# Masking the attention scores in two pieces of 512 columns in a linear attention and FFN kernel

**Profile.** The page is one execution under the profiler, slowest core; times in us unless marked ns, Lnnn a source line. Parts: engine busy times, 40 slices in busy tenths (PEclk is TensorE's granted clock), DMA queues, the critical chain, the costliest instruction groups (busy, mean ns, idle before and its releaser), DMA issues.

```text
span 3154.8 us, 31481 instructions; the slowest of 8 cores (3132.3 to 3154.8 us)
## 1 busy us (share of the span) xinstructions
PE 2087.2 (66%) x11268; PEld 956.6 (30%) x11268; DVE 1283.6 (41%) x1788; ACT 842.4 (27%) x1194; POOL 64.7 (2%) x126
## 2 busy tenths in 40 slices
PE   0777775666686577656865777567848774776385
PEld 0333332333332333233332333233323332333132
DVE  0555554455324432454244433334334343225314
ACT  0222222224211431153115311521152215222311
POOL 1000000000000000000000000000000000000000
PEclk9888887777889689978896889688968886988598
DMA  9677775000131213121312132321222213220241
GB/s 189 170 207 211 220 214 132 7 7 7 30 99 59 66 31 97 61 67 31 94 57 70 34 82 63 83 64 44 57 84 71 65 36 94 70 57 27 80 127 60
DMA packets 171886, 262.19 MB, mean 83 GB/s; under 512 B 40659, under 2 KB 114387, under 8 KB 169684
## 3 DMA queue, kind: packets, MB, share of 16 engines
q1 hardware_dynamic: 154164, 201.38, 23.0%
q0 software_dynamic: 17568, 58.79, 8.6%
HBM read 251.82 MB, written 33.55 MB: 90 GB/s over the span
## 4 chain that ended last, share of the span: by engine, by line
PE 48%; DVE 19%; DMA 13%; ACT 11%; issue 7%; another core or an unknown queue 2%; SPq 1%; DVEq 0%; ACTq 0%
PE PS L517 14%; PE PS L535 13%; PE PS L329 7%; DMA w1d<-wsl_a 5%; DMA w2d<-wsl_c 5%; PE PS L800 4%; DVE z_sb L546 3%; PE PS L693 3%; DMA out<-out_s 2%; DVE st_m L770 2%; ACT h_fm L475 2%; PE PS L765 2%; DVE r_sb L806 1%; DVE r_s L555 1%
## 5 line engine op out<-in xcount | busy, mean ns | idle before, releaser
L535 PE MATMUL PS<-w2r_a,y_fm 128*128 128x512 bf16 x1024 | 279.9, 423 | 216.5 <-DVE z_sb L546 107.0
L329 PE MATMUL PS<-wqkv,x_fma 128*128 128x512 bf16 x1536 | 384.5, 409 | 25.0 <-DVE z_sb L546 6.9
L546 DVE TENSOR_TENSOR z_sb<-PS,z_sb 128x1024 f32<-128x1024 f32 x96 | 117.5, 1224 | 529.9 <-PE PS L535 511.1
L523 ACT ACTIVATE y_fm<-PS,b_s 128x512 bf16<-128x512 f32 x256 | 175.9, 687 | 517.1 <-PE PS L517 500.9
L517 PE MATMUL PS<-h_fm,w1r_a 128*128 128x512 bf16 x1024 | 254.7, 409 | 52.3 <-ACT y_fm L523 23.8
L535 PE MATMUL PS<-w2r_b,y_fm 128*128 128x512 bf16 x1024 | 256.2, 396 | 0.0
L517 PE MATMUL PS<-h_fm,w1r_b 128*128 128x512 bf16 x1024 | 235.6, 390 | 4.9 <-DVE st_m L770 3.0
L329 PEld LDWEIGHTS PS<-wqkv,x_fma 128*128 128x128 bf16 x1536 | 156.9, 103 | 250.8 <-issue 97.0
L535 PEld LDWEIGHTS PS<-w2r_a,y_fm 128*128 128x128 bf16 x1024 | 99.6, 105 | 383.0 <-issue 307.2
L517 PEld LDWEIGHTS PS<-h_fm,w1r_a 128*128 128x128 bf16 x1024 | 104.8, 104 | 197.7 <-issue 98.6
L714 PE MATMUL PS<-ident,khat 128*128 128x128 bf16 x256 | 27.7, 274 | 203.0 <-DVE khat L345 199.3
(11 more groups left out here) (144 smaller groups left out, 2436.4 us busy)
## 6 DMA issues: line engine op xcount, KB each, us to landing
w2r_a<-w2d SPq DMA_DIRECT2D x32, 1024.0 KB, 5.7
w2r_b<-w2d SPq DMA_DIRECT2D x32, 1024.0 KB, 7.7
out<-out_s SPq DMA_DIRECT2D x32, 512.0 KB, 2.9
s1b_a<-fc1sb SPq DMA_DIRECT2D x4, 2048.0 KB, 10.5
s2b_a<-fc2sb SPq DMA_DIRECT2D x16, 512.0 KB, 8.4
s2b_b<-fc2sb SPq DMA_DIRECT2D x16, 512.0 KB, 4.2
g1a<-fc1q POOLq DMA_DIRECT2D x4, 2048.0 KB, 11.8
g2a<-fc2q POOLq DMA_DIRECT2D x16, 512.0 KB, 5.2
```

Of the source, the lines that this page charges most:

```text
L329: op("tensor", lambda e, d=d, s=s, xfm=xfm: e.matmul(PS[g][:, 512 * s:512 * s + 512], xfm[:, 128 * d:128 * d + 128], wqkv[:, 3072 * d + D ...
L523: op("scalar", lambda e, m=m, lo=lo: e.activation(out=y_fm[:, 512 * (m % 8):512 * (m % 8) + 512], in_=PS0[:, lo:lo + 512], func=AF.Silu, b ...
L535: op("tensor", lambda e, m=m, s=s, rbuf=rbuf: e.matmul(PS0[:, 1024 + 512 * s:1536 + 512 * s], y_fm[:, 512 * (m % 8) + 128 * t: 512 * (m % ...
L546: op("vector", lambda e, t=t: e.tensor_tensor(out=z_sb[:, D * t:D * t + D], in0=PS0[:, 1024:2048], in1=z_sb[:, D * t:D * t + D], op=ALU.ad ...
```

**Starting point.**

- median of 5 runs: 3156.32 us
- profiled execution: 3156.32 us
- its span, slowest core (6): 3154.8 us
- spans of the cores: 3132.3 to 3154.8 us
- PE busy: 2087.2 us, 66%
- DVE busy: 1283.6 us, 41%
- ACT busy: 842.4 us, 27%
- mask, L770: 64 operations, 78.3 us
- chain that ended last: PE 48%, DVE 19%, DMA 13%, ACT 11%, issue 7%

**Task.**

```python
# x: (4, 8192, 1024) f32; 16 heads of 64; weights of the FFN are int32 codes with scales per 128 rows
q = elu(x @ Wq.T) + 1; k = elu(x @ Wk.T) + 1; v = x @ Wv.T
def step(carry, qkv):                       # scan over the sequence, causal
    kv_sum = kv_sum + jnp.einsum('bhd,bhe->bhde', k_i, v_i)
    k_sum = k_sum + k_i
    num = jnp.einsum('bhd,bhde->bhe', q_i, kv_sum)
    den = jnp.sum(q_i * k_sum, axis=-1, keepdims=True)
    out_i = num / (den + EPS)
x = layernorm(x + out @ Wo.T)
# FFN: h = layernorm(x); y = silu(h @ w1 + b1); z = y @ w2 + b2
x = layernorm(x + (x + 0.5 * z))
```

**Modification.** The one mask operation over 1024 columns becomes two over 512 columns, four heads each. Each piece reads its own score bank, p0a or p0b; both write st_m under the same name. This holds for both halves of every chunk. The products before and behind it stay as they are.

```diff
-                op("vector", lambda e: e.tensor_tensor(
-                    out=st_m.ap().rearrange("p (h t) -> p h t", t=128),
-                    in0=PS0.ap()[:, 0:1024].rearrange("p (h t) -> p h t", t=128),
-                    in1=umask.ap().unsqueeze(1).to_broadcast([128, 8, 128]),
-                    op=ALU.mult),
-                   reads=["p0a", "p0b", "umask"], writes=["st_m"])
+                for hq in range(2):
+                    op("vector", lambda e, hq=hq: e.tensor_tensor(
+                        out=st_m.ap()[:, 512 * hq:512 * hq + 512].rearrange("p (h t) -> p h t", t=128),
+                        in0=PS0.ap()[:, 512 * hq:512 * hq + 512].rearrange("p (h t) -> p h t", t=128),
+                        in1=umask.ap().unsqueeze(1).to_broadcast([128, 4, 128]),
+                        op=ALU.mult),
+                       reads=[bank(0, hq), "umask"], writes=["st_m"])
```

**Effect.** The kernel needs nearly the same time, 0.30% less.

With the change the kernel takes 0.9970 of the time before, 95% interval 0.9958 to 0.9982: median 3145.9 us, 0.3% or some 9 us faster. Measured a second time beside the kernel before it gave 0.998 (0.9956 to 1.0003), 3145.6 against 3154.4. The forecast was 3152.5 (3144 to 3162), with 0.56 on no change and 0.30 on faster. Over all eight cores the mean span of the profiled execution fell from 3144.3 to 3137.1, by 7.2; the slowest core fell by 10.4.

The account below looks back on a forecast made before the run. The prediction took the score-mask-product chain to bound most chunks. Gains of 4.2 and 2.8 us less losses of 0.6 and 2.1 made about 4 us off 3156, so 3152.5 us, range 3144 to 3162.

Parts of the forecast that it names:

- The mask bounds the time, little hides it: Scores, mask, next products form a chain in each attention chunk; PE waited for 52 of 64 masks, so it bounds most chunks.
- 0.40 earlier, 0.26 dearer, 0.14 net at the lower clock: Per mask: first half starts 0.40 us earlier after four scores, the pair costs 0.26 more, net gain 0.14 at slow clock.
- The 0.69 for half a mask and the 0.11 between two dependent operations: On DVE, two 0.69 us halves plus a 0.11 gap, forced by the shared st_m name, make 1.49 for 1.23.
- The count, 30 gains of 0.14, 14 losses of 0.04, 8 of 0.26: Over the 52 awaited masks: 4.2 us gained at slow clock, 0.6 lost at fast clock, 2.1 lost where DVE came late.
- The term for the three FFN products that reuse the first score bank: Three masks hold up an fc1 product; its bank comes free 0.94 us earlier each, 2.8 us gained.
- each microsecond off a wait comes off the end: The per-mask gains and losses across all chunks were added straight into the kernel's time, about 4 us of 3156.
- The other side: If both halves are paid in most of the 52 waits, up to 13 us lost, giving 3167; slower had 0.14.

**Why the prediction was right, and what it left out.**

**The measured outcome.** The change made the kernel 0.3% faster, 3145.9 us against a forecast of 3152.5. It lies in the range of 3144 to 3162, on the forecast side, but the forecast gain was 4 us, less than half of the 9 measured. The forecast had 0.56 on no change and 0.30 on faster, without a limit between the two; the interval of the ratio, 0.9958 to 0.9982, lies below 1. Main cause: the change lets VectorE start masking on the first bank of scores, 0.43 us earlier at the lower clock of TensorE, which brings the work behind the mask forward; in chunks 16 to 19 of the 32 chunks of 128 tokens this changes how long TensorE runs at its lower clock (86 instead of 104 us on average), and this stretch alone gives 6.2 of the 7.2 us by which the mean span of the cores fell. The first products behind the masks there come only 0.9 us earlier in sum.

**"The mask bounds the time, little hides it": right.** With the early start taken away and both operations kept, TensorE's waits for the mask grew by 13.3 us and the kernel's time by 13. With each piece under a name of its own they shrank by 38 us (75.2 to 37.2) and the kernel took 52 us less, 3100.2.

**"0.40 earlier, 0.26 dearer, 0.14 net at the lower clock": right in kind, slightly low.** The mask starts 0.43 earlier, the pair takes 1.49 for 1.23, and the next product starts 0.17 earlier. The 0.69 for half a mask and the 0.11 between two dependent operations were read from neighbouring rows and held to 0.01. The Trainium skill, "VectorE: DVE Perf Modes", in its section on the TRN2 errata, gives (N + 151) / 0.96 ns for an fp32 tensor_tensor add of N columns; the mask is a product from PSUM to bf16, and the trace agrees with the formula for both lengths (median 692 ns for 512 columns and 1225 ns for 1024, where the formula has 691 and 1224).

**The count, 30 gains of 0.14, 14 losses of 0.04, 8 of 0.26: near.** From the slowest core before to the slowest with the change, 34 waits gained 0.19 on average, most of them at the lower clock, and 18 at the upper one or behind a late VectorE lost 0.15, net 3.7 us where the forecast had 1.5. The term for the three FFN products that reuse the first score bank was 2.8 and measured 2.0 (4.4 to 2.4), or 2.6 on any one core by itself. Together 5.7 us of waits went where 4.3 were forecast.

**The step that failed: that each microsecond off a wait comes off the end.** The sum added gains of chunks as if they kept. Worked out from the traces (means of the cores), chunks 0 to 15 save 2.4 us at the masks and take 1116.7 us before and after; TensorE is busy 1.8 us more in them. Chunk 3, core 1, shows how. Before, from the first score to the operation behind the output product (the one with Wo, L800):

```profile
669.24 1.01 PE L765 MATMUL PS<-qp_fm,k_fm 128*128 128x128 bf16 x8 [1.07 <-ACT qp_fm L760]
...
677.67 4.20 PE L800 MATMUL PS<-wo_s,attn 128*128 128x512 bf16 x16
...
682.05 1.23 DVE L806 SCALAR_TENSOR_TENSOR r_sb<-PS,xb 128x1024 f32<-128x1024 f32 x1 [0.97 <-PE PS L800]
```

With the change:

```profile
671.61 1.01 PE L765 MATMUL PS<-qp_fm,k_fm 128*128 128x128 bf16 x8 [1.07 <-ACT qp_fm L760]
...
679.72 4.37 PE L801 MATMUL PS<-wo_s,attn 128*128 128x512 bf16 x16
...
684.26 1.23 DVE L807 SCALAR_TENSOR_TENSOR r_sb<-PS,xb 128x1024 f32<-128x1024 f32 x1 [1.14 <-PE PS L801]
```

The output product starts 8.11 behind the first score instead of 8.43, but lasts 4.37 instead of 4.20: the clock rose 9.63 behind the first score before and 9.64 with the change, so one more of its matmuls ran at 0.43 instead of 0.22. Of 0.32 us saved 0.16 is left. Over the first five chunks, 1.65 us (5 x 0.33) are saved at the masks and 0.45 arrive on average, though single cores lie between 2.6 and -1.8; over the first sixteen nothing arrives, and TensorE spends 369 us of them at its lower clock instead of 364. The Trainium skill says in "TensorE: Matmul & The Clock Gate", section "What's actually happening", that the window over which activity is judged is "free-running — it doesn't reset when your kernel starts"; by that rule a rise need not move with the chunk, and the rows of chunk 3 agree, with 0.16 of 0.32 returned.

In chunks 16 to 19 the same mechanism works the other way: in chunk 17 of core 5 the clock rose 8.9 instead of 12.6 us behind the first score, and the output product took 3.98 instead of 5.49. Over the four chunks TensorE is busy 4.6 us less for the same products (mean of the cores). The forecast had no term for this. That the total lies in the range is luck: the savings at the masks came back in most chunks, and a term of about the same size that the forecast did not have took their place. A sum of about the right size is no proof of its parts.

**Why the slowest core gained more than the mean** (10.4 against 7.2 in the profiled executions): before, chunks 16 to 19 took 316.7 on two cores and 319.8 to 322.3 on the other six, and the three cores that came out of the first stage last were among the six. With the change all are at 313.8 to 314.8, which gives 8.0 of the 10.4. Another 2.8 are a matter of which core comes last: the slowest core before took 1119.8 for chunks 0 to 15 where the others took some 1116, the slowest with the change 1117.0; chunks 20 to 30 took 1.4 back.

**"The other side", up to 52 x 0.26 = 13 us lost if both halves are paid and nothing is gained:** that case was made, by letting both pieces wait for both banks, and took 3165.2 against 3151.9, 13.3 us more. The 3167 named for it does not follow from its own 13: 3156 and 13 make 3169.

**What stays open.** On two cores of the kernel before, chunk 19 already ran short (173.6 us, 40.5 of them at the lower clock, where the other six took 177.5 to 179.0 with 47.8 or more). With the full change it does on all cores (173.9 on average), with the masks split in part of the chunks on one core of 32 (172.4; the averages are 176.4 to 178.0). So it hangs on timing, but which arrival gives it was not settled. The runs give no reason why the change brings every core there, and no row read before it foretold it. With the pieces in chunks 16 to 19 alone the kernel measured 0.9974 (0.9965 to 0.9984) on one chip and 1.0002 (0.9985 to 1.002) on another, so ratios of 0.2% from one chip bear little; the lengths of the stretches, which agree far better, bear more. With the pieces everywhere but there, the kernel measured 0.9976 (0.9961 to 0.999) although its stretch lost most of the gain; of the 4.7 us that its mean span lies below that of the kernel before, 2.0 lie in chunks 16 to 19 and 1.8 in chunks 20 to 30 (923.5 against 925.3), whose clock was not looked at.

**What to carry to other kernels.**

Splitting an operation by bank pays by the part of its producer that it no longer waits for, less one fixed cost; write the pieces under names of their own, or the consumer still waits for the last piece (0.3% here with one name, 1.6% with two). Where TensorE goes back and forth between its clock levels in every round of a loop, a saving of some tenths of a microsecond per round may be returned by work that now runs at the lower level, or come out as several times itself: judge it by the length of each stretch and its granted clock, on all cores, and not by the wait that it shortened.

**What the runs showed of the hardware.**

- Chunks 2 and 3, which have no FFN work, came to one length: 40.96 to 40.99 us on five of the eight cores before, with TensorE at its lower clock for some 17 of them. With all masks 0.26 dearer (both pieces waiting for both banks) they took 41.4 and 41.2 on average, and with the change 40.8 and 40.9: from either side the second is nearer to 41.0 than the first. That they settle there is an inference from two chunks in a row; no run shows it over more, since the FFN joins in chunk 4.
- One wait in some chunks ended 0.35 us later than its twins: the mask of chunk 17, half 0, started 1.47 behind its first score before, and 1.12 in the chunks without FFN work. It went when chunk 16 alone was split (1.12 then). The trace puts its end down to a transposing product of the FFN (L469) behind the scores. What it is was not found.
